# A recommender tower: gathers without a pace, and half the room for GpSimd's descriptors

### What is the reference?

```
e = stack([tbl_f[ids[:, f]] for f in range(39)], axis=1)   # 2048 x 39 x 64
s = sum(e, axis=-1)                                        # 2048 x 39
z = s[:, ROW] * s[:, COL]                                  # 741 pairs, ROW < COL
h = concatenate([z, dense_ctx], axis=1)                    # 757 columns
h = maximum(h @ W_top1 + b_top1, 0)                        # 757 x 512
h = maximum(h @ W_top2 + b_top2, 0)                        # 512 x 256
y = h @ W_top3                                             # 256 x 1
```

### What does the change do?

A constant `PACED = 0` now stands ahead of both waits in each of the two fetch loops, so that no chunk's gathers wait for earlier gathers. The waits for the ring of rows and for the split weights stay. The room for GpSimd's descriptors is set to 8192 bytes, where the default is 16384.

```diff
+PACED = 0
@@ fetch_a
                 for j in range(NA - SUMMED[c]):
                     i = SUMMED[c] + j
-                    if j >= 2:
+                    if c < PACED and j >= 2:
                         pool.wait_ge(rows_a_in[slot][j % 2], rows_a(c - 2, j % 2) + 16 * (j // 2))
-                    elif n:
+                    elif c < PACED and n:
                         group_ahead_landed(c, t, "a", j)
                     pool.indirect_dma_start(rows[:, slot, i, :], None, gathered[i],
@@ fetch_b
                 for j in range(NB):
                     i = NA + j
-                    if j >= 2:
+                    if c < PACED and j >= 2:
                         pool.wait_ge(rows_b_in[slot][j % 2], rows_b(c - 2, j % 2) + 16 * (j // 2))
-                    else:
+                    elif c < PACED:
                         group_ahead_landed(c, t, "b", j)
@@ kernel
-    nc = bacc.Bacc("TRN2", target_bir_lowering=False, num_devices=1)
+    nc = bacc.Bacc("TRN2", target_bir_lowering=False, num_devices=1, dynamic_dma_scratch_size=8192)
```

### What does the profiler show before the change?

One profiled execution on the slowest core, in us unless ns is written; L12 is line 12 of the kernel. 1 busy time (PEld: TensorE's weight loads), 2 busy tenths in 40 slices (PEclk: granted clock), 3 DMA queues, 4 the chain that ended last, 5 costly groups with the idle time before them and its releaser, 6 DMA issues.

```text
span 269.0 us, 4409 instructions
## 1 busy us (share of the span) xinstructions
PE 193.9 (72%) x1646; PEld 121.9 (45%) x1659; DVE 145.7 (54%) x384; ACT 81.2 (30%) x144; POOL 117.8 (44%) x124
## 2 busy tenths in 40 slices
PE   0677860688953845799983136959967999898995
PEld 0442410115740234465771024635744685576783
DVE  1132623985537457568940325958842799574440
ACT  0354681573003803006320002202420231353332
POOL 6234333777235263543411256647575236642000
PEclk9995975557995557979996558995995799999999
DMA  7989995112994926295899811341111781100000
GB/s 268 386 264 298 398 406 226 20 22 45 389 336 129 343 63 202 73 299 218 268 372 283 208 27 20 105 171 20 27 21 22 210 280 22 23 16 15 2 0 0
DMA packets 13557, 43.70 MB, mean 162 GB/s; under 512 B 3216, under 2 KB 4256, under 8 KB 13408
## 3 DMA queue, kind: packets, MB, share of 16 engines
q1 hardware_dynamic: 9392, 39.42, 41.7%
q0 software_dynamic: 3712, 3.81, 6.7%
q10 hardware_dynamic: 432, 0.19, 0.3%
HBM read 43.14 MB, written 0.27 MB: 161 GB/s over the span
## 4 chain that ended last, share of the span: by engine, by line
DMA 57%; PE 12%; issue 11%; POOL 10%; another core or an unknown queue 4%; DVE 4%; ACT 1%; POOLq 0%; DVEq 0%
DMA rows<-tab,idc 56%; POOL rows L451 7%; POOL rows L466 4%; PE ph L1256 3%; PE ph L1257 3%; PE ph L1260 3%; DMA idc<-ids_cols 1%; DVE z L646 1%; PE ph L1280 1%; PE ph L1276 1%; PE ph L1277 1%; ACT h L971 1%; DVE hots L564 1%; DVE picked L591 0%
## 5 line engine op out<-in xcount | busy, mean ns | idle before, releaser
L451 POOL DMA_INDIRECT rows<-tab,idc x68 | 69.3, 1019 | 74.6 <-DMA rows<-tab,idc 61.8
L466 POOL DMA_INDIRECT rows<-tab,idc x48 | 46.0, 959 | 51.6 <-DMA rows<-tab,idc 41.7
L1256 PE MATMUL ph<-z_hi,w_hi 126*128 126x512 f32 (+1 forms) x96 | 46.9, 488 | 4.6 <-DVE z L646 2.2
L1260 PE MATMUL ph<-z_lo,w_hi 126*128 126x512 f32 (+1 forms) x96 | 42.2, 440 | 7.4 <-DVE z_lo L652 7.4
L1257 PE MATMUL ph<-z_hi,w_lo 126*128 126x512 f32 (+1 forms) x96 | 41.4, 432 | 0.0
L1260 PEld LDWEIGHTS ph<-z_lo,w_hi 126*128 126x128 f32 (+1 forms) x96 | 20.4, 212 | 13.6 <-DVE z_lo L652 8.6
L1256 PEld LDWEIGHTS ph<-z_hi,w_hi 126*128 126x128 f32 (+1 forms) x96 | 20.4, 213 | 12.3 <-issue 6.0
L617 DVE TENSOR_REDUCE bsum<-rows 128x3 f32<-128x192 f32 x16 | 5.6, 352 | 36.4 <-DMA rows<-tab,idc 36.4
L564 DVE TENSOR_SCALAR hots<-hots,fc 125x2048 bf16<-125x2048 bf16 x28 | 20.8, 755 | 7.3 <-ACT hots L906 7.3
L611 DVE TENSOR_REDUCE asum<-rows 128x3 f32<-128x192 f32 (+2 forms) x16 | 6.8, 433 | 31.3 <-DMA rows<-tab,idc 31.3
L591 DVE SCALAR_TENSOR_TENSOR picked<-slot_b,fc,g 128x512 bf16<-128x512 bf16 x28 | 20.3, 741 | 5.3 <-PE g L1170 5.3
(11 more groups left out here) (88 smaller groups left out, 264.7 us busy)
## 6 DMA issues: line engine op xcount, KB each, us to landing
stage<-middle SPq DMA_DIRECT2D x17, 800.0 KB
hots<-shelf_scratch SPq DMA_DIRECT2D x17, 512.0 KB, 9.7
stage<-early SPq DMA_DIRECT2D x3, 768.0 KB
stage<-middle SPq DMA_DIRECT2D x3, 750.0 KB
stage<-early SPq DMA_DIRECT2D x3, 640.0 KB
rows<-tab,idc POOLq DMA_INDIRECT x116
slot_b<-slot_scratch SPq DMA_DIRECT2D x8, 224.0 KB, 12.2
stage<-early SPq DMA_DIRECT2D x3, 512.0 KB
```

The costliest lines, as they stand in the source:

```text
L451: pool.indirect_dma_start(rows[:, slot, i, :], None, gathered[i], bass.IndirectOffsetOnAxis(ap=idc[:, n, i:i + 1], axis=0)).then_inc(rows_ ...
L466: pool.indirect_dma_start(rows[:, slot, i, :], None, gathered[i], bass.IndirectOffsetOnAxis(ap=idc[:, n, i:i + 1], axis=0)).then_inc(rows_ ...
L1256: pe.matmul(ph[m][:, :], hi, z_hi[0:n, zi, :], start=(k == 0), stop=False)
L1260: mm = pe.matmul(ph[m][:, :], hi, z_lo[0:n, zi, :], start=False, stop=(k == KCH - 1))
```

### How fast was the old version?

| What | Value |
|---|---|
| time of the timed runs | 270.8 us |
| span of the profiled execution | 269.0 us |
| PE busy | 193.9 us (72%) |
| DVE busy | 145.7 us (54%) |
| POOL busy, x124 | 117.8 us (44%) |
| bulk loads, queue q1 | 39.42 MB, 41.7% of 16 engines' span |
| gathers, queue q0 | 3.81 MB, 6.7% of 16 engines' span |
| DMA engines' busy share, 0 to 20 us / 20 to 40 us | 0.85 / 0.98 |

### Faster or slower?

Run time went down by 26.8%.

The changed kernel takes 198.4 us, the median of 2 runs (197.06 to 199.68), where it took 270.8 us before. The ratio is 0.732, with a 95% interval of 0.723 to 0.741. Of the kernels further down, runs more than 1.5% above the fastest of the same kernel are left out of the times and ratios, and the profile of the kernel with four gathers in flight is of such a longer run (214.3 us).

The account below looks back on a forecast made before the run. The prediction took gather latency, not bandwidth, as the bound: of VectorE's 67.7 us idle ahead of row sums about 31 us would return, from 270.8 us before to 240 us, range 225 to 257.

Parts of the forecast that it names:

- latency and not bandwidth was the limit: Where the change acts: GpSimd idles 103.5 us for landed gathers, VectorE 67.7 us ahead of the row sums needing them.
- GpSimd would issue about every 1.25 us: Without the pace: 0.94 us per gather plus a gap of about 0.30 us; 116 gathers in about 144 us, not 240.
- the smaller room would be no limit: GpSimd's halved descriptor room was expected to be no limit; no time was given for it.
- The step that failed: VectorE's row sums: somewhat under half of 67.7 us of idle returns, about 31 us, mostly 140 to 160 us and first two chunks.
- the next wait: Behind each row sum VectorE meets bulk loads, whose queue needs 112 us of all engines, and PE's results.
- The tail: From 220 us on PE is nearly full, 23.73 of 25 us, so this part only moves forward.
- The opposite case: Small-packet queues delay bulk loads in the first 40 us, or GpSimd stalls inside gathers: about 280 us; slower by over 2% 0.05.

### Why the time fell by 72 us, more than twice the forecast

**The cause.** A gather was issued only when the second one ahead of it had landed. While bulk loads ran a gather took 5 to 6 us to land (medians of 5.7 and 5.2 us with two in flight), so the gathers came too late for the row sums that stand at fixed places of VectorE's program; VectorE waited 67.7 us in all for them, and PE, the bulk loads and the later work waited behind VectorE. With that pace kept for every gather but row sums that read a constant tile and wait for nothing, the last result was ready at 193.8 us, against 193.3 us in the changed kernel. With no gathers at all the kernel took 196.0 us. So the waits of the row sums are the cost of the pace, and without the pace what is left of the gathers' cost is about 2 us, not clear of the noise.

Idle time of VectorE ahead of the row sums, and the profiled span, in five kernels and the one without gathers:

| Kernel | idle ahead of row sums, us | span, us | span over the changed kernel's, us |
|---|---|---|---|
| before | 67.7 | 269.0 | 73.7 |
| pace on the first two chunks | 65.5 | 254.5 | 59.2 |
| pace on the last two chunks | 34.8 | 224.8 | 29.5 |
| pace of four for all gathers (a run of 214.3 us) | 18.1 | 212.5 | 17.2 |
| no pace (the change) | 0 | 195.3 | 0 |
| no gathers | 0 | 192.9 | -2.4 |

**What held.** That latency and not bandwidth was the limit, that GpSimd would issue about every 1.25 us (116 issues took from 4.19 to 156.2 us, 1.31 us each), and that the smaller room would be no limit: with the default room and no pace the kernel took 197.7 us, with the smaller room 198.4 us.

**The step that failed** is the share of the 67.7 us that was taken to come back: "somewhat under half, about 31 us", because VectorE would meet "the next wait" behind each row sum. All of it came back: of the 73.7 us by which the profiled span shrank, 67.7 us are these waits, 5.6 us other idle time of VectorE and 0.4 us its busy time. Both reasons given for the discount were waits that depended on VectorE themselves:

- The bulk loads were counted as 112 us of work for all engines that could become the next limit. They were held up by full buffers. Their issuing engine's largest waits for buffers that PE and VectorE had to free sum to 170.5 us, and to 102.6 us after the change; with the pace kept and row sums that wait for nothing they were 104.1 us. From 60 to 120 us the DMA engines' share rose from 0.60 (the mean of 0.68, 0.55 and 0.56) to 0.96 (0.98, 0.90, 1.00) with the same 39.42 MB in all. The work fitted into the shorter time: 56.5% of 195.3 us is 110 us.
- PE's results were counted as given. But PE ran the same program more slowly behind the waiting VectorE: its mean granted clock was 0.816, with stretches at or near half the full speed (0.50 from 40 to 60 us, the lower level of 1.2 GHz, where PE was busy for 9.67 of 20 us). It is 0.956 now, and PE's busy time fell from 193.9 to 172.1 us. With the pace kept and row sums that wait for nothing it was 172.9 us, so it was these waits, and not the gathers' pace itself, that cost PE its time.

These are the stretches of the kernel before on which both points rest (from:to, length, busy us of PE, weight loads, DVE, ACT and POOL, granted clock, DMA share, GB/s):

```profile
40.00:60.00 20.00, 9.67 (x30) 2.14 (x30) 13.55 (x26) 9.57 (x18) 12.60 (x12) 0.50 0.29 97
60.00:80.00 20.00, 16.11 (x180) 11.31 (x180) 10.24 (x21) 3.35 (x7) 9.21 (x9) 0.89 0.68 244
80.00:100.00 20.00, 10.50 (x50) 3.44 (x55) 11.17 (x30) 8.19 (x15) 9.65 (x10) 0.54 0.55 192
100.00:120.00 20.00, 15.19 (x152) 10.22 (x146) 12.12 (x21) 2.33 (x4) 9.00 (x10) 0.78 0.56 173
```

DVE's idle time outside the row sums fell too, from 55.6 us (269.0 less 145.7 less 67.7) to 50.0 us (195.3 less 145.3). In sum no new wait took the place of the old ones.

**The tail.** The forecast said that from 220 us on, where PE is nearly full, the end "only moves forward". That nearly held: from the third row sum of the last chunk (at 221.88 us) to the end it was 47.1 us before and 44.8 us after the change. More came from the stretch ahead of it, to which the forecast gave no size: from the third chunk's first row sum to that place it was 55.6 us before, 44.6 us with the pace on the first two chunks alone and 45.9 us after, some 10 us less. Waits ahead of row sums inside that stretch do not explain it, as they were 3.8 us before and 4.6 us with the pace on the first two chunks. But the kernel before had two gaps of VectorE there with a releaser that the profile doesn't name:

```profile
DVE mid_picked L601 <- remote: 8.7, 2, 4.7
```

By the program both are waits for a look-up of PE. No other profile shows them, not even the one of the kernel that kept the pace with row sums that wait for nothing; whether the waits of the row sums caused them is not settled. The kernel with the pace on the first two chunks alone took 256.3 us where 255 to 264 us were expected, on the ground that waits ahead of row sums would go. They hardly went (67.7 to 65.5 us in all), and 11.1 of the 14.5 us by which its span is shorter come from that stretch, so the agreement is in part luck.

**The opposite case** that was named, deep queues of small packets that hold up the bulk loads, did not occur: one gather every 1.31 us with a median of 5.6 us to landing means about four in flight (an estimate, 5.6 / 1.31), and without any gathers the time is only about 2 us shorter, which is not clear of the noise.

**The waits of a part are not its price.** Before the change only 12.5 us of the row sums' waits lay after 166 us. Yet with the first two chunks freed and the last two paced, the row sums of the last two waited 34.8 us and the kernel took 226.6 us, 28 us more than without any pace. Freed alone, the last two chunks saved 17.0 us (273.3 to 256.3), the first two 46.6 us (273.2 to 226.6), in one run each; both together save 72 to 76 us against the kernel before on the same chip.

### What carries over to other kernels?

If an in-order engine idles for a transfer and the other queues wait for that engine, do not discount the idle time for "the next wait" before looking at what those other queues wait for: a load that waits for a buffer is not a limit. A pace for transfers has to be sized by the landing time under load divided by the interval at which they are to be issued, here 5.7 us by 1.25 us, between four and five; two in flight cost 72 us, four in flight some 13 us (211.1 against 198.4 us), and no pace nothing that could be measured. Price a wait by a run that removes it, since freeing one part makes the waits of the next part grow.

### What did the runs show of the hardware?

A gather of 128 rows of 256 bytes took a median of 2.5 us from issue to landing when no bulk load ran, and 5.2 to 5.7 us while bulk loads kept the DMA engines busy, both with two in flight. Without a pace it took 5.7 to 5.9 us in the first 120 us, hardly more. The Trainium skill, page "DMA: Bandwidth & Descriptors", section "Anatomy of one DMA — SWDGE (gpsimd) path", fits a transfer issued by GpSimd as about 2.0 us plus its bytes at 436 GB/s, for these 32 KB an estimate of 2.1 us. The runs come near that only in the quiet stretch; under load the measured 5 to 6 us decides, and it is that difference which makes two in flight too few for an issue every 1.25 us.

The busy time of a gather on GpSimd, 0.94 us, tells nothing of its landing. The Trainium skill, page "Perfetto Trace Analysis", section "Per-instruction lifecycle: what the profiler-reported window actually captures", says that the recorded end of such an instruction is the end of making its descriptors; the traces agree, with 0.94 us beside 2.5 to 5.9 us.

Halving the room for descriptors changed neither the gaps of GpSimd (0.30 us) nor, beyond the intervals, the time, with some four gathers in flight.
